# A recommender tower: ScalarE's second shift, the last macro's pair transposes, the order of the end, and eight ids a load

### Which function is being tuned?

```python
e = jnp.stack([tbl_0[ids[:, 0]], ..., tbl_26[ids[:, 26]]], axis=1)   # 2048 x 27 x 128
dot = jnp.einsum('bnd,bmd->bnm', e, e)
z = dot.reshape(2048, 27 * 27)[:, idx]          # the 351 pairs i < j
h = jnp.concatenate([z, dense_ctx], axis=1)     # 2048 x 367
h = jnp.maximum(h @ W_top1 + b_top1, 0.0)       # 367 x 512
h = jnp.maximum(h @ W_top2 + b_top2, 0.0)       # 512 x 256
y = h @ W_top3                                  # 256 x 1
```

### What does the change do?

On ScalarE, from the second macro on, `shift_ids(m + 1, 1)` comes after the evictions of the tile's transposed rows instead of before them. On TensorE, in the last macro, the transposes of the previous macro's pairs come before the row transposes of tile 14. At the end, the last half of tile 15's products is issued after the second of four blocks of the first layer, the other two blocks follow, and `layer2_tail(0, 0)` moves behind `turn_tail(1)`. Eight products of the identity with itself, into a bank that is not read, are put ahead of the first look-up. SyncE reads eight ids into its registers at a time instead of nine.

```diff
+    WARM_UPS = 8
-            AT_A_TIME = 9
+            AT_A_TIME = 8
-            def layer1_tail(h, t=None):
+            def layer1_tail(h, parts=range(N1), t=None):
+
                 pe.wait_ge(turned_read, LAST * 2 + 2 * h + 1)
                 if h == 0:
                     pe.wait_ge(dense_in, LAST * 16 + 16)
                     pe.wait_ge(look_read, use_of["turn", TILES - 1, 1] + 1)
-                for n in range(N1):
+                for n in parts:
...
                     look_up(m, 5)
+                if m == LAST:
+                    turn_feats(m - 1)
                 if m > 0:
                     turn_rows(2 * m)
...
-                if m > 0:
+                if 0 < m < LAST:
                     turn_feats(m - 1)
...
             spread_ids(2)
+
+            for _ in range(WARM_UPS):
+                nc.tensor.matmul(mlp[0][:, 0:P], ident[:, :], ident[:, :], start=True, stop=True)
             look_up_first()
...
             turn_rows(TILES - 1, TG - 1)
-            layer1_tail(0, TILES - 1)
-            layer2_tail(0, 0)
+
+            layer1_tail(0, range(2), TILES - 1)
+            products(TILES - 1, QUADS // 2, QUADS)
+            layer1_tail(0, range(2, N1))
             layer3(LAST - 1)
             turn_tail(1)
+            layer2_tail(0, 0)
             layer1_tail(1)
...
                     copy_looked_up(m, 4)
-                shift_ids(m + 1, 1)
+                if m == 0:
+                    shift_ids(1, 1)
                 if (m, 5) in look_no:
                     copy_looked_up(m, 5)
                 if m > 0:
                     copy_turned(2 * m)
+                    shift_ids(m + 1, 1)
```

### Where does the old version spend its time?

The page is one execution under the profiler, slowest core; times in us unless marked ns, Lnnn a source line. Parts: engine busy times, 40 slices in busy tenths (PEclk is TensorE's granted clock), DMA queues, the critical chain, the costliest instruction groups (busy, mean ns, idle before and its releaser), DMA issues.

```text
span 360.4 us, 14440 instructions
## 1 busy us (share of the span) xinstructions
PE 343.6 (95%) x6174; PEld 311.5 (86%) x6174; DVE 242.4 (67%) x272; ACT 163.4 (45%) x345; POOL 253.1 (70%) x270
## 2 busy tenths in 40 slices
PE   2998999999999999999999899989999899998997
PEld 1898889898989999989899799989999798997876
DVE  5898978896189943899267970979348881881231
ACT  4786543543527334381534535182443724433312
POOL 6778777777777777777777777777777777777000
PEclk9999999999999999999999999999999999999999
DMA  7996427432333333332232333232421321221000
GB/s 200 256 262 181 110 75 197 121 112 83 97 91 99 88 105 84 91 87 83 86 111 56 87 101 101 83 82 72 135 82 55 115 72 53 55 53 54 20 4 0
DMA packets 18001, 35.13 MB, mean 97 GB/s; under 512 B 6003, under 2 KB 7549, under 8 KB 17938
## 3 DMA queue, kind: packets, MB, share of 16 engines
q0 software_dynamic: 8320, 17.06, 17.8%
q1 hardware_dynamic: 9074, 16.90, 16.7%
q10 hardware_dynamic: 544, 0.26, 0.4%
HBM read 34.19 MB, written 0.01 MB: 95 GB/s over the span
## 4 chain that ended last, share of the span: by engine, by line
PE 89%; ACT 4%; DVE 3%; DMA 2%; issue 2%; SPq 0%; DVEq 0%
PE look L417 24%; PE look L419 21%; PE prod L459 14%; PE mlp L472 11%; PE mlp L478 7%; PE look L398 7%; PE look L538 2%; DMA emb<-in_tbl 2%; ACT shifted L657 2%; PE mlp L467 2%; DVE byj L824 1%; PE mlp L517 1%; ACT emb L666 1%; ACT feats L248 1%; DVE table_lo L789 1%
## 5 line engine op out<-in xcount | busy, mean ns | idle before, releaser
L364 POOL DMA_INDIRECT rows<-in_tbl,index x260 | 252.1, 970 | 80.3 <-issue 78.1
L802 DVE TENSOR_SCALAR hot<-shifted 125x1056 fp32r<-125x1056 f32 (+3 forms) x185 | 195.7, 1105 | 73.4 <-PE look L419 64.8
L417 PE MATMUL look<-hot,table_hi 125*128 125x256 f32 x674 | 170.6, 292 | 1.9 <-issue 1.5
L419 PE MATMUL look<-hot,table_lo 125*128 125x256 f32 x674 | 163.1, 281 | 0.0
L417 PEld LDWEIGHTS look<-hot,table_hi 125*128 125x128 f32 x674 | 126.7, 188 | 7.6 <-issue 3.0
L419 PEld LDWEIGHTS look<-hot,table_lo 125*128 125x128 f32 x674 | 127.0, 188 | 0.2
L666 ACT COPY emb<-look 128x256 f32<-128x256 f32 (+1 forms) x90 | 33.6, 461 | 77.0 <-PE look L419 47.9
L657 ACT ACTIVATE shifted<-id_rows,shifts 125x512 f32<-125x512 int32 (+1 forms) x78 | 50.7, 702 | 39.1 <-DVE hot L802 35.1
L459 PEld LDWEIGHTS prod<-emb 128*26 128x26 f32 x4096 | 43.7, 103 | 13.2 <-issue 2.8
L459 PE MATMUL prod<-emb 128*26 128x26 f32 x4096 | 53.3, 191 | 1.5 <-issue 0.7
L472 PE MATMUL mlp<-feats_t,w_sb 128*128 128x256 f32 x168 | 39.0, 385 | 0.9 <-DVE feats_t L810 0.9
(11 more groups left out here) (59 smaller groups left out, 114.2 us busy)
## 6 DMA issues: line engine op xcount, KB each, us to landing
id_rows<-in_ids_t SPq DMA_DIRECT2D x35, 256.0 KB
rows<-in_tbl,index POOLq DMA_INDIRECT x260
single_rows<-in_tbl SPq DMA_DIRECT2D x256, 0.5 KB
emb<-in_tbl SPq DMA_DIRECT2D x5, 448.0 KB
byj<-in_tbl SPq DMA_DIRECT2D x2, 448.0 KB
w_sb<-in_tbl SPq DMA_DIRECT2D x2, 448.0 KB
emb<-in_tbl SPq DMA_DIRECT2D x1, 560.0 KB
id_rows<-in_ids_t SPq DMA_DIRECT2D x4, 128.0 KB
```

Of the source, the lines that this page charges most:

```text
L364: nc.gpsimd.indirect_dma_start(out=rows[r][:, i * DIM:(i + 1) * DIM], out_offset=None, in_=tables[order[first + i]], in_offset=bass.Indire ...
L417: nc.tensor.matmul(half, table_hi[k + i][0:ROWS_P, c, :], seen, start=(c == 0 and i == 0), stop=False, skip_group_check=True)
L419: last = nc.tensor.matmul(half, table_lo[k + i][0:ROWS_P, c, :], seen, start=False, stop=(c == CHUNKS[k] - 1), skip_group_check=True)
L802: nc.vector.tensor_scalar(hot[x % HOTS][0:ROWS_P, 0:pieces * PIECE].rearrange("p (a b) -> p a b", b=PIECE), shifted[use % 2][0:ROWS_P, 0:p ...
```

### What were the times without the change?

| What | Value |
| --- | --- |
| Median of 3 runs | 362.19 us (361.98 to 364.53) |
| Profiled execution: time, span | 363.28 us, 360.4 us |
| TensorE matmul (PE) busy | 343.6 us, 95% |
| TensorE weight load (PEld) busy | 311.5 us, 86% |
| GpSimd (POOL) busy | 253.1 us, 70% |
| VectorE (DVE) busy | 242.4 us, 67% |
| ScalarE (ACT) busy | 163.4 us, 45% |
| Chain that ended last | PE 89%, ACT 4%, DVE 3%, DMA 2%, issue 2% |
| PE busy from 0 to 20 us, 20 to 60 us | 13.05 us, 38.05 us |
| PE busy from 330 us to the end | 27.71 us |

### What was predicted before the run?

TensorE was taken to bound the kernel, busy 343.6 of 360.4 us, so mainly its gaps could be won: 2.9 + 1.1 + 1.4 + 0.2 = 5.6 us, a little reappearing as other waits. Predicted 357.0 us, range 355.3 to 359.6.

### Did it help?

Change in run time: -1.2%.

| What | Before | After |
| --- | --- | --- |
| Median | 362.61 us (4 runs, 361.98 to 364.53) | 358.78 us (4 runs, 356.55 to 360.58) |
| Ratio after to before | | 0.9876, 95% interval 0.9833 to 0.9920 |
| Span of the profiled execution | 360.4 us | 354.7 us |
| PE busy | 343.6 us (95%) | 343.6 us (97%) |

The kernel became 3.8 us faster. TensorE is busy as long as before, with the eight warm-up products (3.4 us) now among its work; what went are its gaps. The profiled execution is the fastest of the four: two took 356.55 and 357.36 us at a mean granted clock of 1.000, two 360.20 and 360.58 us at 0.995.

What follows compares the result with a forecast made beforehand.

Steps and rivals of the forecast that it cites:

- waits that come back: After the sum of 5.6 us: a little of the gain will reappear as other waits.
- the three waits of 2.9 us in all: In three macros TensorE's row transposes wait for ScalarE's evictions, 2.9 us in all, the longest 1.0 us.
- The shift behind the evictions: ScalarE's 1.34 us shift put behind the evictions starts them some 1.2 us sooner; 2.9 us taken off.
- The strongest objection: Later shift starves VectorE's one-hot rows; forecast: shift ends near 201.9 us, in time for 202.45 us. Slower: chance 0.03.
- The worst case that the forecast named: The later shift starves VectorE's one-hot rows, adding its whole 1.34 us in each of seven macros: near 366 us.
- The pair transposes ahead of tile 14's rows: VectorE's copies run behind 1.75 us of row transposes; first layer's 0.9 us wait goes, 1.1 us with dispatch lag.
- The new order of the end: Two first-layer blocks move behind the last products; VectorE's transposition and packing start 1.7 us sooner; last half's first layer gains 1.4 us.
- The warm-up products: They fall into the 2.4 us wait for the first table; VectorE paces 14 to 50 us, so 0.2 us counted.
- Eight ids a load: Eight ids a load changes nothing on the path.

### Why the prediction came out as it did

The forecast was 357.0 us: from the 362.19 us known then, a sum of 5.6 us gives 356.6 us, which leaves 0.4 us for waits that come back. The median came to 358.78 us, 3.8 us below the 362.61 us beside it. The main cause of the gain is the one named first: ScalarE's second shift stood in front of evictions that TensorE was waiting for. With that one move alone the kernel took 359.51 instead of 362.69 us, 3.2 us less (ratio 0.9913, interval 0.9882 to 0.9944), and the three waits of 2.9 us in all were gone from the trace. The terms as they were measured, 3.2, 1.06, 0.5 and nothing, come to 4.8 us. When the whole change was run again it took 357.85 instead of 362.69 us, 4.8 us less; that the two agree so closely is in part luck, for the 3.2 us alone have an interval of 2.0 to 4.3 us.

Term by term:

- **The shift behind the evictions (forecast 2.9 us, measured 3.2 us): right.** The strongest objection, that VectorE would starve for shifted ids, fell: the shift ended at 200.40 us and VectorE took its ids up at 201.13 us with no idle time. A wait of the busiest engine was bought off with slack of 0.7 us on an engine that had it. The worst case that the forecast named, 1.34 us lost in each of seven macros, counts one macro too many: the shift was moved in six, which would make 8.0 us.
- **The pair transposes ahead of tile 14's rows (forecast 1.1 us, measured 1.06 us in the trace): right.** TensorE's lead grew from 4.29 to 5.35 us there, and the first layer no longer waited for VectorE's copies; with the shift alone moved that wait of 0.9 us was still there. No run made this move by itself, so its share of the time is read from traces only.
- **The new order of the end (forecast 1.4 us, measured 0.5 us): the size was wrong.** From the first layer of the last macro's first half to the end took 360.4 - 342.67 = 17.73 us before and 354.7 - 337.46 = 17.24 us after. The step that failed was to count the moved products at the 0.7 us a quarter that they take when first-layer work stands between them. With three quarters in a row TensorE paused for 0.98 to 1.25 us inside them, in all five traces that have this order; with the old order put back the pause was 0.25 us. VectorE's transposition, which was to start 1.7 us sooner, so started 0.6 us sooner (5.62 instead of 6.24 us behind that first layer). With the old order put back on the changed kernel this end took 18.2 us, so by that trace the new order is worth about 1 us; the medians, 358.29 and 357.85 us, differ by 0.4 us, within their scatter.
- **The warm-up products (forecast 0.2 us): right that they bring next to nothing.** Without them the kernel took 357.15 us, with them 357.85 us. They take 3.4 us and delay the first look-up by 1.0 us; what the higher rate behind them wins back ends at a table that VectorE makes, whose look-ups began at 14.89 to 15.84 us in the five traces with them and at 14.93, 15.64 and 15.75 us in the three without. The lead of 1.59 us at tile 1 was not theirs: with the shift alone moved tile 1's rows also began at 48.80 us. In the profiled execution of before, TensorE had stood for 1.52 us until 31.57 us; VectorE finished a table's low part at 31.47 us there, and ScalarE had waited 1.31 us for that table's transfer.
- **Eight ids a load (forecast: nothing on the path): not shown wrong, but argued too simply.** One load of ids took 0.74 instead of 2.18 us, which let SyncE send the weights at 48.5 instead of 55.1 us, into the transfers of tile 1's last rows. TensorE then waited 1.2 to 1.6 us there in three traces and 6.0 us in a fourth, where the clock fell to half as well. Yet with nine ids a load waits of 0.9 and 1.3 us for gathered rows were still there, and the kernel took 357.46 us beside 364.0 us for the kernel before (ratio 0.9832, interval 0.9800 to 0.9864); with eight it was 357.85 beside 362.69 us (0.9867, interval 0.9828 to 0.9906). By the ratios eight ids would have cost 1.3 us, which intervals that overlap so widely neither show nor rule out. Holding the weights back alone gave 357.84 beside 364.0 us (0.9859).

What the sum left out is that last point: a lead won in front of a gather is only kept if the rows are there. Of the 1.59 us at tile 1, 0.14 us were left behind its rows. The remaining difference between the terms and the median lies in the executions: two of the four took 360.20 and 360.58 us at a clock of 0.995 and two 356.55 and 357.36 us at 1.000. An execution that was traced at 0.991 shows how such a loss can arise (a 6.0 us wait for gathered rows, and the clock at 1.2 GHz from the middle of it until 61 to 62 us, 6.6 us in all), but the ones at 0.995 left no trace, so for them this is argued and not shown.

On the gathered rows, the Trainium skill, "DMA: Bandwidth & Descriptors", section "Issuing engines are not separate DMA queues", says that transfers issued from SyncE and GpSimd run on the same 16 DMA engines and interleave. The one trace with a 7.54 us gather agrees as far as it goes: the DMA engines' share stood at 1.10 while it was awaited, with the weights on them. In the first trace after the change the gathers' queue moved no packet from 50 to 51 us while SyncE's moved 167; with the weights held back the gathers' queue moved 31 there and SyncE's none. Had the 1.2 to 1.6 us of waiting come from the weights alone, holding them back should have saved that much; a ratio of 0.9859 against 0.9867 does not show it.

### What carries over to other kernels?

When the busiest engine waits for an in-order engine, look at what that engine does just ahead of the awaited instruction: if its consumer has slack, a swap of two instructions takes the whole wait away, and the consumer's next start minus the new end says beforehand whether it may be moved. Do not take for granted that many tiny instructions moved into one unbroken run keep their spaced-out time (here 3.2 us for three quarters instead of 2.2 us), and read the run's own pauses in the trace. Before counting a gain, look for the next supplier: here GpSimd issued its last gather at 333.68 us, the last packet of it ended at 336.00 us, and TensorE used that group at 336.78 us. So by an estimate from this trace some 0.8 us are left to win on TensorE in front of that group before the gathers have to come sooner.

### What did the runs show of the hardware?

- The pause inside a long run of small products came in front of the same matmul record of the program, the 6039th (after 121 of the run's 192 records with the warm-ups, after 137 without their 16), and lasted 0.98 to 1.25 us in every trace that had the run. With other work between the quarters it came at that record too, and lasted 0.25 us. The profile puts it down to "issue": the engine waited for nothing that was recorded. The Trainium skill, "Runtime: NRT & Kernel Launch", section "Instruction fetch mechanics", says that engines fetch instructions in blocks through a DMA queue of their own and that the cost of crossing into a new block is mostly hidden. The traces speak for such a fetch, and then it was not hidden: in all six traces that have the pause, long or short, a packet of 16384 bytes on the queue for instructions started 2.36 to 2.65 us before the products went on (2.36 to 2.39 us in five of them) and ended 1.26 to 1.49 us before. No run changed the fetch itself, so the cause is not shown by a test.
- Reading eight ids into SyncE's registers took a median of 0.74 us, reading nine 2.18 us: nearly three times the time for one value more.
- The granted clock fell from 2.4 to 1.2 GHz in the stretch from 54 to 55 us, after TensorE had been idle since 50.6 us, and rose again between 61 and 62 us, after it had been busy since 56.6 us. At the lower level 4.43 us of work replaced 2.45 us.
